# Element-major score stacks, maxima issued by ScalarE, values projected for 32 heads at once, three stack buffers

### Which function is being tuned?

```python
q, k, v = heads(x @ Wq.T), heads(x @ Wk.T), heads(x @ Wv.T)      # 32 heads, dk = 16
# blocks of 128 queries see their own and the previous block of 128 keys
scores = einsum('bhnrd,bhncd->bhnrc', qb, kw) / sqrt(dk)
scores = where((dist >= 0) & (dist <= window) & (key_global >= 0), scores, min)
probs = softmax(scores)
out = einsum('bhnrc,bhncd->bhnrd', probs, vw) ... @ Wo.T
x = layernorm(x + out)
```

### What was edited?

Values are projected once in a batch for all 32 heads (512 columns) instead of once in two rounds for 16 (256 columns). There are three stack buffers instead of four, and the loads of the stacks stand later in the plan. Rows of a stack are ordered by element and then by copy, instead of by copy and then by element. The maxima's three DMAs are issued by ScalarE in a step of its own. From the second batch on, VectorE does the whole subtraction that gives x_lo; GpSimd does its quarter only in the first batch.

```diff
-STACKS = 4
+STACKS = 3
...
-        at += [(t - HR - 3.6 + HR * k / len(s_items), "score_max", r, *s) for k, s in enumerate(s_items)]
-        at.append((t - 3.3, "max_t", r))
-
-        at += [(t - 23.4, "proj_q", r), (t - 21.2, "proj_k", r), (t - (19.0 if r >= 2 else 21.1), "load", r)]
-        if r % 2 == 0:
-            at += [(t - 13.8 + n, "proj_v", r, n) for n in range(TILES)]
+        at += [(t - HR - 4.0 + HR * k / len(s_items), "score_max", r, *s) for k, s in enumerate(s_items)]
+        at += [(t - 3.7, "max_t", r), (t - 2.7, "max_in", r)]
+
+        at += [(t - 23.4, "proj_q", r), (t - 21.2, "proj_k", r), (t - 16.0, "load", r)]
+        if r % PER_BATCH == 0:
+            at += [(t - 13.8 + 1.5 * n, "proj_v", r, n) for n in range(TILES)]
...
-        v_sb = sb("v_sb", [P, 2, TILES, 2 * HR, DK + 1], F32)
+        v_sb = sb("v_sb", [P, 2, TILES, HEADS, DK + 1], F32)
...
-                    sp.dma_start(k_st[rows, r % STACKS], parts_dram[1, r, 0:repeat].rearrange("a (d h) t -> (a d) h t", d=DK)
+                    sp.dma_start(k_st[rows, r % STACKS], parts_dram[1, r, 0:repeat].rearrange("a (d h) t -> d a h t", d=DK)
                                  ).then_inc(k_stacked[r % STACKS], 16)
-                    sp.dma_start(q_st[rows, r % STACKS], parts_dram[0, r, src].rearrange("(d h) t -> d h t", d=DK).unsqueeze(0)
-                                 .broadcast_to([repeat, DK, HR, T])).then_inc(q_stacked[r % STACKS], 16)
+                    sp.dma_start(q_st[rows, r % STACKS], parts_dram[0, r, src].rearrange("(d h) t -> d h t", d=DK).unsqueeze(1)
+                                 .broadcast_to([DK, repeat, HR, T])).then_inc(q_stacked[r % STACKS], 16)
...
-                    sp.wait_ge(x_lo_pool, r + 1)
+                    sp.wait_ge(x_lo_pool, 1)
...
-                if kind == "max_t":
-                    sp.wait_ge(m_step, 4 * (r + 1))
-                    sp.wait_ge(q_stacked[r % STACKS], 16 * 3 * (r // STACKS + 1))
-                    for n in range(3):
-                        sp.dma_start(q_st[ROWS + n:ROWS + n + 1, r % STACKS].rearrange("o h (i t) -> o (h i) t", i=TILES),
-                                     m_part[:, n]
-                                     ).then_inc(m_stacked[r % 2], 16)
...
-                if kind == "split_x":
+                if kind == "split_x" and r == 0:
                     pool.wait_ge(x_hi_done, r + 1)
                     pool.tensor_tensor(x_lo[:, KC - 1], x_raw[:, KC - 1], x_hi[:, KC - 1].bitcast(F32), ALU.subtract).then_inc(x_lo_pool, 1)
...
-                    wait_full(act, ("proj_v", PER_BATCH * r - 2, TILES - 1))
+                    wait_full(act, ("proj_v", PER_BATCH * (r - 1), TILES - 1))
+                    wait_full(act, ("proj_k", PER_BATCH * r - 1))
...
+                if kind == "max_in":
+
+                    act.wait_ge(m_step, 4 * (r + 1))
+                    act.wait_ge(q_stacked[r % STACKS], 16 * 3 * (r // STACKS + 1))
+                    for n in range(3):
+                        act.dma_start(q_st[ROWS + n:ROWS + n + 1, r % STACKS].rearrange("o h (i t) -> o (h i) t", i=TILES),
+                                      m_part[:, n]).then_inc(m_stacked[r % 2], 16)
...
-                    dve.tensor_tensor(x_lo[:, :-1], x_raw[:, :-1], x_hi[:, :-1].bitcast(F32), ALU.subtract).then_inc(x_lo_done, 1)
+                    dve.tensor_tensor(x_lo[:], x_raw[:], x_hi[:].bitcast(F32), ALU.subtract).then_inc(x_lo_done, 1)
...
-                            pe.wait_ge(x_lo_pool, r // PER_BATCH + 1)
+                            pe.wait_ge(x_lo_pool, 1)
...
-                            mm = pe.matmul(ps[:, 0:2 * FR], xt[:, k, step[2] * P:(step[2] + 1) * P], wt[:, w, k, f0:f0 + 2 * FR],
+                            mm = pe.matmul(ps[:], xt[:, k, step[2] * P:(step[2] + 1) * P], wt[:, w, k],
```

More of the change, by code:

```diff
@@ L363, in _ @@
                         act.wait_ge(const_done, 10)
-                    act.activation(v_sb[:, r // 2 % 2, step[2], :, 0:DK], ps[:, 0:2 * FR].rearrange("p (h d) -> p h d", d=DK),
+                    act.activation(v_sb[:, r // PER_BATCH % 2, step[2], :, 0:DK], ps[:].rearrange("p (h d) -> p h d", d=DK),
                                    ACT.Copy).then_inc(g_free[bank_of[step][0]], 1)
@@ L622, in _ @@
                             h = 4 * step[2] + n
-                            mm = pe.matmul(ps_o[32 * n:32 * n + DK + 1, j * P:j * P + width], v_sb[:, r // 2 % 2, j, r % 2 * HR + h],
+                            mm = pe.matmul(ps_o[32 * n:32 * n + DK + 1, j * P:j * P + width], v_sb[:, r // PER_BATCH % 2, j, r % PER_BATCH * HR + h],
                                            probs[:, (HR * r + h) % SLOTS, 2 * P * j:2 * P * j + width],
```

### Where does the old version spend its time?

How to read it: one execution, slowest core, us unless ns; L and a number is a source line. 1 busy time by engine, 2 the same in 40 slices (tenths; PEclk the granted TensorE clock), 3 DMA queues, 4 the chain that set the end, 5 groups by cost and what they waited for, 6 DMA issues and landing times. The chain is left out here.

```text
span 1034.2 us, 14949 instructions
## 1 busy us (share of the span) xinstructions
PE 762.3 (74%) x5125; PEld 587.7 (57%) x5125; DVE 570.8 (55%) x1988; ACT 336.7 (33%) x590; POOL 173.7 (17%) x167
## 2 busy tenths in 40 slices
PE   4569688798989339988857789898992259999500
PEld 3447476576768226756535577777772148888400
DVE  4266657476676216666515866666646962222175
ACT  4004334233334214434434413122113623333112
POOL 2001000132222230000000101010001332222274
PEclk9679989888999759989888999999996559999855
DMA  8435767454454313333025040202013435555376
GB/s 258 120 100 154 213 182 200 99 108 126 105 117 106 63 17 94 105 107 100 18 73 204 20 163 22 81 1 77 5 41 127 157 116 166 166 164 162 106 225 218
DMA packets 72925, 121.18 MB, mean 117 GB/s; under 512 B 13395, under 2 KB 42835, under 8 KB 69779
## 3 DMA queue, kind: packets, MB, share of 16 engines
q1 hardware_dynamic: 62563, 101.47, 33.2%
q0 software_dynamic: 10288, 18.75, 7.8%
HBM read 75.66 MB, written 44.04 MB: 116 GB/s over the span
## 5 line engine op out<-in xcount | busy, mean ns | idle before, releaser
L438 DVE CUSTOM_DVE_ANT_0 masked<-ps_s,mask 128x256 bf16<-128x256 f32 (+1 forms) x512 | 169.8, 386 | 151.6 <-PE ps_s L561 146.7
L381 ACT ACTIVATE probs<-ps_e 128x512 f32<-128x512 f32 (+1 forms) x256 | 125.6, 542 | 100.5 <-PE ps_e L587 98.6
L561 PE MATMUL ps_s<-k_st,q_st 96*128 96x256 bf16 (+1 forms) x512 | 90.2, 281 | 45.7 <-DMA q_st<-parts_dram 30.5
L580 PE MATMUL ps_e<-q_st,k_st 99*128 99x256 bf16 (+1 forms) x512 | 96.2, 270 | 3.9 <-DMA q_st<-m_part 3.9
L333 POOL DMA_INDIRECT s_dram<-e_value,e_index x32 | 50.6, 1582 | 218.4 <-DMA s_dram<-e_value,e_index 133.0
L1261 DVE TENSOR_TENSOR l_lo<-ps_x,l_hi 128x512 fp32r<-128x512 f32 x39 | 27.0, 691 | 98.8 <-ACT l_hi L1162 98.8
L561 PEld LDWEIGHTS ps_s<-k_st,q_st 96*128 96x128 bf16 x512 | 40.0, 105 | 65.0 <-DMA q_st<-parts_dram 35.0
L580 PEld LDWEIGHTS ps_e<-q_st,k_st 99*128 99x128 bf16 x512 | 47.4, 102 | 36.5 <-issue 12.7
L359 ACT ACTIVATE parts<-ps_g 128x512 bf16<-128x512 f32 x32 | 19.1, 597 | 140.9 <-PE ps_g L548 136.0
L548 PE MATMUL ps_g<-x_lo,w_hi 128*128 128x512 f32 x128 | 37.0, 413 | 33.6 <-POOL x_lo L337 33.6
L623 PE MATMUL ps_o<-probs,v_sb 128*17 128x256 f32 (+1 forms) x1024 | 60.9, 383 | 0.3 <-ACT probs L381 0.3
(11 more groups left out here) (231 smaller groups left out, 1581.8 us busy)
## 6 DMA issues: line engine op xcount, KB each, us to landing
parts_dram<-parts SPq DMA_DIRECT2D x32, 384.0 KB, 10.3
y_dram<-s_raw SPq DMA_DIRECT2D x39, 256.0 KB, 2.0
s_dram<-zeros SPq DMA_DIRECT2D x16, 512.0 KB, 7.2
s_raw<-s_dram SPq DMA_DIRECT2D x16, 512.0 KB, 4.0
k_st<-parts_dram SPq DMA_DIRECT2D x16, 384.0 KB, 4.9
q_st<-parts_dram SPq DMA_DIRECT2D x16, 384.0 KB
x_raw<-in_x_t SPq DMA_DIRECT2D x4, 1024.0 KB, 14.0
k_st<-parts_dram SPq DMA_DIRECT2D x16, 256.0 KB, 5.2
```

Source lines behind the costliest of these rows:

```text
L381: act.activation(probs[:, head % SLOTS, c0:c1], ps_e[e % 3][:, 0:c1 - c0], ACT.Exp).then_inc(exp_done, 1)
L438: last = dve.tensor_tensor_reduce(out=masked[:, s % 2, n * width:(n + 1) * width], in0=ps_s[s % 2][:, n * width:(n + 1) * width], in1=mask ...
L561: mm = pe.matmul(ps[:, n * width:(n + 1) * width], q_st[0:ROWS, r % STACKS, h, i * P:(i + 1) * P], k_st[0:ROWS, r % STACKS, h, (i + 1) * P ...
L580: mm = pe.matmul(ps_e[e % 3][:, c0:c0 + width], k_st[0:MROWS, r % STACKS, h, j * P:(j + 1) * P], q_st[0:MROWS, r % STACKS, h, j * P:j * P ...
```

### How fast was the old version?

| | us |
|---|---|
| time, median of 3 runs | 1033.07 (1030.44 to 1035.58) |
| the profiled execution's own time | 1035.98 |
| its span | 1034.2 |
| TensorE matmuls busy | 762.3 (74%) |
| VectorE busy | 570.8 (55%) |
| ScalarE busy | 336.7 (33%) |
| GpSimd busy | 173.7 (17%) |

### What did the forecast say?

TensorE was taken to set the pace of the attention stage except at a few waits. The terms 33 + 2 + 12 + 3 - 4 gave about 46 us less, so 987 us, range 970 to 1006.

### Faster or slower?

The kernel now needs 4.4% less time.

| | us |
|---|---|
| before, median | 1034.32 (1030.44 to 1039.21) |
| changed, median | 989.17 (987.21 to 991.7) |
| ratio | 0.9563, interval 0.9512 to 0.9613 |
| the profiled execution's span | 989.0, was 1034.2 |

A forecast was written before the change was run, and what follows sets the result against it.

The forecast's parts named there:

- The loads: Attention stage, TensorE's waits for stacks (30.5 us): sooner load issue and sixteen elements outermost in query copies bring 12 us.
- the maxima on ScalarE: ScalarE spends about 1.82 us a round on three issues, mostly in its slack; charged 4 us in all.
- Moving GpSimd's quarter of x_lo to VectorE: Last batch's projections: nearly all of TensorE's 33.6 us wait goes, counted as 33, plus 2 for slow matmuls after it.
- Values for 32 heads: Attention stage, value projections on TensorE: half as many steps, of 512 columns instead of 256, save about 3 us.
- The way to a slower time: Stack loads still taking 20 us against about 13 us lead: sixteen rounds lose 7 us each, near 1100 us; slower 0.05.

### Why was the prediction right, and its sum was not?

The prediction said 987 us and the kernel took 989.17 (ratio 0.9563, interval 0.9512 to 0.9613). The total held; the sizes of its terms did not. The loads were priced far too low, the maxima on ScalarE and the rest far too cheap, and these errors cancel: that the total came out is luck.

**The main cause is the order of the stacks' rows.** Alone, with element first and copies inside, it took the kernel before from 1032.57 to 971.25 us, 61 us; put back in the changed kernel it made that 1044.05 us, 55 us slower than with the new order and 1% slower than the kernel before. Beside the rest of the change, slow loads cost more than in the kernel before: TensorE waited 74.1 us for them, against 30.5. The prediction gave loads 12 us, from one wait for stacks of 30.5 us. What it missed is that slow loads hold up other transfers, those issued behind them first of all. A 128 KB load issued behind two query copies landed after 17.6 us, and 9.3 with the new order alone; the atoms' loads 14.3 and 5.8; the indirect scatters 5.6 and 3.5. So with the row order alone a wait of 14.2 us for atoms, which the prediction didn't look at, fell to 0.6 (the rest of the change removes it too: in the changed kernel with the old row order the atoms, issued ahead of the loads, landed in 4.5 us and were not waited for), and the pause of 33.6 us for GpSimd, whose scatters each wait for the one before, shrank to 18.0.

The Trainium skill (DMA: Bandwidth & Descriptors, "Why a DMA increments its semaphore by 16 and not by 1") has the rule that the size of the slowest dimension caps the engines that a transfer uses, three for three outermost copies. The trace agrees: in the kernel before, with the last loads of a round under way, the busy share of the 16 DMA engines was 0.20 and 0.17, about 3 of 16; with the new order it was about 1 (1.02 over 8 us).

**Moving GpSimd's quarter of x_lo to VectorE, 33 us plus 2 for the slow matmuls after the pause.** Moved alone it gave 31.4 us (1001.17 against 1032.57), so the mechanism and nearly its size were right in the kernel before. In the company of the new row order it is worth less: moved back in the changed kernel it cost 11.3 us, with a pause of 12.6. What was wrong here is to take a wait from the trace before at its full size beside a change that shortens the chain it hangs on.

**Maxima on ScalarE, minus 4 us, "mostly in its slack".** It is minus 20.6: with SyncE issuing them again the changed kernel took 968.59 us. The term priced the issues alone; what they are issued beside, and what waits behind them, cost more. In round 0 ScalarE issued the maxima while SyncE issued 1.5 MB of loads: TensorE waited 7.43 us for them and then ran 6.1 us at half clock (0.50), and by the next round the kernel was 9.3 us behind the one with SyncE, which issues the maxima first. Also, ScalarE has the time (34% busy), but it runs its steps in order: it stood 22.8 us, in seven pieces, at issues before its copy of the outputs (a wait that is not there with the maxima on SyncE), and TensorE waited 6.6 us for exponentials. How the remaining 11 us divide is not shown. Nor was taking the maxima off SyncE needed for loads to land soon: TensorE's waits for loads were 14.3 us with them on ScalarE and 14.7 with them back on SyncE.

**Values for 32 heads, plus 3 us.** Not shown. By subtraction, the kernel with the maxima back on SyncE (968.59 us, 0.9378 of before) has no pause for GpSimd and yet is at most 2.7 us faster than the row order alone (971.25 us, 0.9369), which has a pause of 18.0. So values, three buffers, later loads and the changed places in the plan together cost some 15 to 19 us, an estimate from two runs on different chips. Waits for loads of 14.7 against 3.9 us, and for VectorE at the transposes of 10.1 against 4.0, are a part of it; the rest is open.

**The way to a slower time** was real: loads that stay slow against a lead of four heads. With the old row order in the changed kernel TensorE waited 74.1 us in twelve waits for loads, 6.2 us each on average where 7 had been priced for each of sixteen rounds, and the kernel was slower than before by a ratio of 1.0107 (1.0067 to 1.0147). The time said for it, 1100 us, was too high: it added 112 us to the forecast, where the waits for loads rose by 59.8 us (14.3 to 74.1) and the time by 54.9.

### What carries over to other kernels?

Read a DMA's landing time together with those of its neighbours: a pattern with a few copies outermost slowed transfers of other tensors behind it, and reordering the rows brought more than all the other edits. Don't add waits of one trace as if they were independent; ask first what shortens the chain that a wait hangs on. A slack engine is a poor place for a DMA that waits for another engine if its next step in order feeds the busiest one, and an issue on another queue can lose its place ahead of the large transfers.

### What did the runs show of the hardware?

With query copies that have three and two copies outermost, the last loads of a round ran at a DMA share of 0.17 to 0.20; with sixteen elements outermost the share was about 1, and a 128 KB load behind them landed in 9.3 us and not in 17.6.

Three DMAs of 8 KB, issued by ScalarE beside 1.5 MB of loads issued by SyncE, took 7.7 us to land at the median in round 0 of the changed kernel. With the loads planned 19 heads ahead their median from 60 to 340 us was 8.9 us, with the loads 16 heads ahead 3.3, and on SyncE's own queue ahead of the loads, with the row order alone, 2.0 us. The Trainium skill (DMA: Bandwidth & Descriptors, "Issuing engines are not separate DMA queues") says that transfers from any of these engines "ultimately run on the same 16 DMA engines and interleave with each other"; the runs agree.

Two pauses of 1.95 and 1.79 us, 3.7 us in all, were followed by a granted clock of 0.54 over 7 us. Two groups of matmuls in it took 1.56 and 3.19 us, and 1.05 and 1.71 us later at full clock: 2.0 us more on these alone, so a short wait can cost half as much again.
